# Context prepared by groups of four, weights laid out by the host, and a shorter scale chain in a two-layer attention and feed-forward kernel

### What is the reference?

```python
x = x + L0_xattn(ctx_768, _layernorm(x), mask, ...)   # 2 heads, keys from context and from x
x = x + L0_ffn(_layernorm(x), ...)                    # ternary weights, 8-bit activations, inner 512
x = x + L1_xattn(_layernorm(x), ctx_768, ...)         # 1 head, keys from context alone
x = x + L1_ffn(_layernorm(x), ...)                    # 4-bit blocks of weights, 16-bit activations, inner 384

# in L0_xattn:
xn, ln = layernorm(context), layernorm(x)
q = ln @ Wq.T
kv = concatenate([xn @ Wkv.T, ln @ Wlkv.T], axis=1)
# q and k: rmsnorm by head; softmax over 77 + 128 masked keys; @ v; @ Wo.T + bo

# in L0_ffn, each weight:  scale = 1 / clip(mean(|w|), 1e-5);  clip(round(w * scale), -1, 1) / scale

# in L1_ffn, on whole tensors:
def act_qdq(x):
    scale = maximum(max(abs(x)) / 32767, 1e-12)
    return clip(round(x / scale), -32768, 32767) * scale
```

### What was edited?

The context is normalised and transposed by groups of four items: two groups ahead of the pipeline, the group n + 2 or n + 3 within round n. The host hands over the first attention's weights and the ternary feed-forward weights already transposed, and all vectors as one table, so the transposes and copies of these weights fall away (GpSimd writes the rounded ternary weights straight to their place). The moments of `x` are taken by groups of four as well. VectorE's maxima over the last feed-forward's weights stand in three places between the rounds. In the last feed-forward the scale and its inverse are worked out from columns prepared earlier, and the last gate maximum is taken in three parts.

```diff
 sync:
+            for g, (a, b) in enumerate(((0, GT), (GT, 2 * GT))):
+                sp.dma_start(craw[:, a:b, 0:DC], A["ctx_768"][a:b]...).then_inc(sig(f"ctx{g}_loaded"), 16)
+            sp.dma_start(table[:], A["vectors"]).then_inc(sig("vectors_loaded"), 16)
...
 gpsimd:
+            pool.memset(craw[:, :, DC:DC + 1], 1.0).then_inc(sig("pool_set"), 1)
+            pool.wait_ge(sig("pool_set"), 1)
+            pool.affine_select(out=ident[:], ...).then_inc(sig("consts_ready"), 1)
+            pool.memset(first_row[:], 0.0)
+            pool.memset(penalty[:], 0.0)
...
-                pool.tensor_scalar(tern[i], w, 1.0, None, ALU.min).then_inc(sig("tern_ready"), 1)
+                pool.tensor_scalar(rounded[i], w, 1.0, None, ALU.min).then_inc(sig("tern_ready"), 1)
 tensor:
-            tp(PS[0][:, 0:128], wq_n[:], ident[:])
-            tp(PS[0][:, 128:256], wo_n[:], ident[:])
...
-            for k in range(CB):
...
-                for b in bs:
-                    last = tp(PS[(3 + k) % 8][0:DC + 1, (b - 6 * k) * SC:(b - 6 * k + 1) * SC],
-                              craw[:, b, :], ident[0:SC, 0:SC])
+            def context_transposed(m):
+                pe.wait_ge(sig("ctx_scaled"), m + 1)
+                if m >= 2:
+                    pe.wait_ge(sig("vc_copied"), m - 1)
+                for j in range(GT):
+                    last = tp((bS[0] if m == 1 else bA[2])[0:DC + 1, j * SC:(j + 1) * SC], craw[:, m * GT + j, :],
+                              ident[0:SC, 0:SC])
+                last.then_inc(sig("cT_bank_ready"), 1)
...
 stream_keys(m):
+                pe.wait_ge(sig("cT_ready"), min(m + 2, NG))
 step(n):
                 x_transposed(n + 1)
+                if 0 <= n < NG - 2:
+                    context_transposed(n + 2)
...
-            def tern_transposed(i):
...
 scalar:
+            for g in range(2):
+                act.dma_start(X[:, g * GT:(g + 1) * GT, :], ...).then_inc(sig(f"x{g}_loaded"), 16)
+                act.dma_start((w0T, wkvT)[g][:], A[("w0T", "wkvT")[g]]).then_inc(sig("w0_loaded"), 16)
...
+            def context_squares(m):
+                g = slice(m * GT, (m + 1) * GT)
+                act.wait_ge(sig("ctx_centred"), m + 1)
+                f(csq[:, g, :], craw[:, g, 0:DC], ACT.Square).then_inc(sig("csq_ready"), 1)
...
+            def context_copied(m):
+                act.wait_ge(sig("cT_bank_ready"), m + 1)
+                f(cT[:, m * CTOK:(m + 1) * CTOK], (bS[0] if m == 1 else bA[2])[0:DC + 1, 0:CTOK], ACT.Copy
+                  ).then_inc(sig("cT_ready"), 1)
...
 step(n):
+                    if n + 2 < NG:
+                        log = context_log(n + 2)
                     exponentials(n - 1, 2)
+                    if n + 2 < NG:
+                        context_inverse(n + 2, log)
...
                 normalised_T(n + 1)
+                if 0 <= n < NG - 2:
+                    context_copied(n + 2)
...
+                if n + 3 < NG:
+                    context_squares(n + 3)
+                    first_inverse_deviation(n + 3)
+                if n == 0:
+                    weights_summed()
...
-            def tern_copy(i):
...
 vector, context:
+            def context_centred(m):
+                g = slice(m * GT, (m + 1) * GT)
+                dve.wait_ge(sig(f"ctx{min(m, 2)}_loaded"), 16)
+                small(nc.vector.tensor_reduce(cmean[:, g], craw[:, g, 0:DC], AX.X, ALU.add))
+                small(nc.vector.tensor_scalar(cmean[:, g], cmean[:, g], 1.0 / DC, None, ALU.mult))
+                nc.vector.tensor_tensor(craw[:, g, 0:DC], craw[:, g, 0:DC],
+                                        cmean[:, g].unsqueeze(2).to_broadcast([SC, GT, DC]), ALU.subtract
+                                        ).then_inc(sig("ctx_centred"), 1)
...
 vector, step(n):
                     queries_mean_square(n)
+                    if n + 2 < NG:
+                        context_sum(n + 2)
...
+                    if n + 2 < NG:
+                        context_scaled(n + 2)
                     score_max(n, 0)
                     score_bias(n, 0)
...
+                if n + 3 < NG:
+                    context_centred(n + 3)
+                    load_moments(n + 3)
...
 vector, ahead of the rounds and between them:
+            context_centred(0)
+            context_centred(1)
+            context_sum(0)
+            load_moments(0)
+            context_scaled(0)
+            context_sum(1)
+            normalise(0)
...
+            context_affine(0)
+            context_scaled(1)
+            load_moments(1)
...
-            for n in range(-2, 2):
-                step(n)
-            dve.wait_ge(sig("wf1_loaded"), 16 * 3)
+            step(-1)
+            step(0)
+            dve.wait_ge(sig("wf1_loaded"), 16 * 3)
+            block_max(0)
+            block_max(1)
+            step(1)
+            block_max(2)
...
+            step(2)
             dve.wait_ge(sig("wsum_ready"), 1)
...
 vector, last feed-forward:
+            def unit_columns(unit, inverse):
+                if inverse is None:
+                    small(v.reciprocal(col(22), col(unit)))
+                    inverse = 22
+                v.tensor_scalar(col(FLOOR[unit]), col(inverse), 1e-12, None, ALU.mult)
+                small(v.tensor_scalar(col(STEP[unit]), col(unit), 1.0 / QMAX, None, ALU.mult))
...
             def scale_of(c, k, unit):
-                small(v.tensor_scalar(col(c), amax[:, k:k + 1], unit, 1.0 / QMAX, ALU.mult, ALU.mult))
-                small(v.tensor_scalar(col(c), col(c), 1e-12, None, ALU.max))
-                small(v.reciprocal(col(c + 1), col(c)))
-                return v.tensor_scalar(col(c + 1), col(c + 1), unit, None, ALU.mult)
+                v.tensor_scalar(col(c + 1), amax[:, k:k + 1], 1.0 / QMAX, col(FLOOR[unit]), ALU.mult, ALU.max
+                                ).then_inc(sig("dve_step"), 1)
+                steps[0] += 1
+                v.tensor_scalar(col(c), amax[:, k:k + 1], col(STEP[unit]), 1e-12, ALU.mult, ALU.max)
+                dve.wait_ge(sig("dve_step"), steps[0])
+                return v.reciprocal(col(c + 1), col(c + 1))
...
-            f1_gate_max(NG - 1)
+            for c in range(F1C):
+                dve.wait_ge(sig("f1_g_copied"), F1C * (NG - 1) + (c + 1))
+                last = v.tensor_reduce(hmaxs[:, NG - 1 + c:NG + c], GATE[:, c, (NG - 1) * TOK:NG * TOK], AX.X, ALU.max,
+                                       apply_absolute_value=True)
...
 host:
+    given["w0T"] = _np.concatenate([inputs["L0_xattn_" + w].T for w in ("Wq", "Wo", "Wlkv")], axis=1)
+    given["wkvT"] = inputs["L0_xattn_Wkv"].T
+    for v, w in (("wg0T", "gate"), ("wu0T", "up"), ("wd0T", "down")):
+        given[v] = inputs["L0_ffn_w_" + w].T
```

More of the change, by code:

```diff
@@ L83, in fused_blocks @@
         dev_consts = sb("dev_consts", [128, 3, GT])
[L85 to L90, removed]
+        table = sb("table", [128, N_VEC + 2 * D])
+        vec = {name: table[0:n, i:i + 1] for i, (name, n) in enumerate(_VECTORS)}
+        bo_all = table[:, N_VEC:N_VEC + 2 * D].rearrange("p (i d) -> p i d", i=2)
         g_head = sb("g_head", [128, HEADS])
         eps_col = sb("eps_col", [128, 2])
[L93 to L102, removed]
+        w0T = sb("w0T", [D, 4 * D])
+        wqT, woT, wlkvT = w0T[:, 0:D], w0T[:, D:2 * D], w0T[:, 2 * D:4 * D]
         wkvT = sb("wkvT", [DC, 2 * D])
@@ L287, in _ @@
[L287 to L295, removed]
@@ L297, in _ @@
-            for v in sorted(vec):
-                if not v.startswith(("qn", "kn")):
-                    sp.dma_start(vec[v][:], A[v].rearrange("(p a) -> p a", a=1)).then_inc(sig("vectors_loaded"), 16)
+            for g, (a, b) in enumerate(((0, GT), (GT, 2 * GT))):
+                sp.dma_start(craw[:, a:b, 0:DC], A["ctx_768"][a:b].rearrange("b s d -> s b d")
+                             ).then_inc(sig(f"ctx{g}_loaded"), 16)
+            sp.dma_start(table[:], A["vectors"]).then_inc(sig("vectors_loaded"), 16)
@@ L303, in _ @@
[L303 to L307, removed]
+                             ).then_inc(sig(f"x{2 * g}_loaded"), 16)
@@ L308, in _ @@
+            for t, name in ((wg_n, "wg0T"), (wu_n, "wu0T")):
+                sp.dma_start(t.rearrange("p c i -> p (c i)"), A[name]).then_inc(sig("wf0_loaded"), 16)
+            sp.dma_start(wd_n, A["wd0T"].rearrange("(c p) i -> p c i", p=128)).then_inc(sig("wf0_loaded"), 16)
             for t, name in ((wg1_n, "L1_ffn_w_gate"), (wu1_n, "L1_ffn_w_up")):
@@ L363, in _ @@
             terns = (wg_n, wu_n, wd_n)
+            rounded = [w[:].rearrange("p (c i) -> p c i", c=F0C) for w in (wgT, wuT)] + [wdT[:]]
             pool.wait_ge(sig("binv_ready"), 1)
@@ L860, in _ @@
             pe.wait_ge(sig("x_added"), NG)
-            pe.wait_ge(sig("wT_copied"), 2)
+            pe.wait_ge(sig("qms_ready"), NG)
+            pe.wait_ge(sig("vc_copied"), NG)
+            pe.wait_ge(sig("tern_ready"), 2)
             gate_up(0, 0, 0)
@@ L1103, in first_inverse_deviation @@
```

(180 more changed lines are left out.)

182 lines of the change are left out of this document (40 added, 142 removed).

### What does the profiler show before the change?

How to read it: one execution, slowest core, us unless ns; L and a number is a source line. 1 busy time by engine, 2 the same in 40 slices (tenths; PEclk the granted TensorE clock), 3 DMA queues, 4 the chain that set the end, 5 groups by cost and what they waited for, 6 DMA issues and landing times.

```text
span 439.0 us, 6502 instructions
## 1 busy us (share of the span) xinstructions
PE 306.6 (70%) x2018; PEld 206.5 (47%) x2027; DVE 349.0 (79%) x893; ACT 310.1 (71%) x604; POOL 117.8 (27%) x143
## 2 busy tenths in 40 slices
PE   0488897999999964756676799878998500000896
PEld 0355674766777732433443478764443100000496
DVE  5965778987876878799887678985887999999963
ACT  1377785787779666698777956987879995683270
POOL 2030008951012353334484399100000001000000
PEclk9999998999999988597657899998999955555799
DMA  6460000000000000000000000000000000000033
GB/s 167 111 180 2 0 1 2 1 1 1 1 2 2 2 0 2 0 2 0 0 2 1 0 2 1 2 0 1 1 0 0 0 0 1 0 0 0 0 98 97
DMA packets 16185, 7.54 MB, mean 17 GB/s; under 512 B 4948, under 2 KB 16022, under 8 KB 16151
## 3 DMA queue, kind: packets, MB, share of 16 engines
q1 hardware_dynamic: 15111, 6.59, 5.8%
q10 hardware_dynamic: 1040, 0.52, 0.4%
HBM read 5.02 MB, written 2.10 MB: 16 GB/s over the span
## 4 chain that ended last, share of the span: by engine, by line
PE 46%; DVE 24%; issue 15%; ACT 12%; POOL 1%; DMA 1%; POOLq 0%; ACTq 0%; DVEq 0%
PE bank L1021 6%; PE bank L1047 5%; PE bank L608 3%; ACT arena L1296 3%; DVE umaxs L2117 2%; DVE arena L2134 2%; PE bank L640 2%; ACT arena L1305 2%; PE bank L626 2%; PE bank L545 2%; DVE scratch L1827 2%; DVE bst L1704 1%; PE bank L764 1%; DVE scratch L2128 1%; PE bank L589 1%
## 5 line engine op out<-in xcount | busy, mean ns | idle before, releaser
L1054 PE MATMUL bank<-wgT,wuT 128*128 128x512 bf16 x15 | 4.9, 495 | 57.6 <-DVE arena L2170 57.6
L1529 ACT ACTIVATE scratch<-arena,magic_cols,scales 128x1536 f32<-128x1536 f32 x14 | 23.0, 1663 | 23.8 <-DVE scales L2072 9.9
L479 POOL PARTITION_ALL_REDUCE amax<-pmax x5 | 3.3, 653 | 131.5 <-DVE pmax L2158 40.1
L1178 ACT ACTIVATE arena<-bank,arena 128x205 f32<-128x205 f32 x64 | 32.6, 522 | 0.7 <-DVE arena L1664 0.6
L749 PE MATMUL bank<-ident,arena 128*128 128x128 f16 x128 | 15.3, 257 | 22.7 <-ACT arena L1296 22.1
L1054 PEld LDWEIGHTS bank<-wgT,wuT 128*128 128x128 bf16 x16 | 1.9, 121 | 60.9 <-issue 60.2
L1288 ACT ACTIVATE arena<-bank,arena 128x512 f32<-128x512 f32 x32 | 21.8, 684 | 11.7 <-PE bank L732 11.6
L1486 ACT ACTIVATE arena<-bank 128x512 f32<-128x512 f32 x48 | 26.7, 592 | 4.7 <-PE bank L1021 4.7
L1296 ACT ACTIVATE arena<-scratch,magic_cols,arena 128x512 f16<-128x512 f32 x32 | 24.2, 805 | 3.1 <-DVE arena L1845 3.1
L1021 PE MATMUL bank<-XT,wu1T 128*128 128x512 f32 x48 | 21.8, 601 | 5.5 <-ACT arena L1486 5.5
L749 PEld LDWEIGHTS bank<-ident,arena 128*128 128x128 f16 x128 | 9.0, 112 | 32.0 <-ACT arena L1296 31.3
(11 more groups left out here) (267 smaller groups left out, 1047.6 us busy)
## 6 DMA issues: line engine op xcount, KB each, us to landing
out_x<-X SPq DMA_DIRECT2D x8, 256.0 KB, 2.3
X<-in_x SPq DMA_DIRECT2D x3, 512.0 KB, 5.6
X<-in_x ACTq DMA_DIRECT2D x1, 512.0 KB, 5.4
arena<-in_ctx SPq DMA_DIRECT2D x2, 231.0 KB
arena<-in_ctx SPq DMA_DIRECT2D x1, 462.0 KB
XT<-in_L_ffn_w_gate SPq DMA_DIRECT2D x1, 256.0 KB, 5.2
XT<-in_L_ffn_w_up SPq DMA_DIRECT2D x1, 256.0 KB, 5.4
XT<-in_L_ffn_w_down SPq DMA_DIRECT2D x1, 256.0 KB, 5.4
```

The lines of the kernel that those rows point to most:

```text
L1178: last = f(P[j % 2][:, h, :], bS[h][:, (j % 2) * KEYS:(j % 2 + 1) * KEYS], ACT.Exp, bias=nb[:, j, h:h + 1], scale=fq[s][:, j, h:h + 1], ac ...
L1529: f(tmp[s], GATE[:, :, bass.ds(n * TOK, TOK)], ACT.Identity, bias=MC, scale=scale).then_inc(sig(name), 1)
```

### How fast was the old version?

| | before |
|---|---|
| time, median of three | 442.31 us |
| profiled execution | 440.84 us, span 439.0 us |
| TensorE busy | 306.6 us, 70% |
| VectorE busy | 349.0 us, 79% |
| ScalarE busy | 310.1 us, 71% |
| GpSimd busy | 117.8 us, 27% |
| chain that ended last | PE 46%, DVE 24%, issue 15%, ACT 12% |

### What happened to the run time?

Run time went up by 1.1%.

The kernel became slower by about 1.1%: 447.01 us against 442.32 us (medians of nine runs each), a ratio of 1.011 with a 95% interval of 1.0072 to 1.0148. The profiled execution took 445.63 us, its span is 443.7 us. Executions of one kernel differ by some us and in TensorE's mean granted clock (the changed kernel took 443.99 us at 0.860 and 450.06 us at 0.835), so medians are compared, and a trace stands for its own execution alone.

A forecast was written before the change was run, and what follows sets the result against it. The opening was taken as bound by serial context preparation, with TensorE busy without a gap in steady rounds. Sum: 442.3 - 14 (start) + 4.5 (rounds) - 1 (ternary transposes) - 2.5 (last feed-forward) = 429.3 us; predicted 429, range 421 to 437.

The forecast's parts named there:

- what the rounds give back: Pipelined rounds: the other six context groups' work moves in, charged 0.8 to 2 us a round in five; net loss about 4.5 us.
- this way to the other side: Context hops between VectorE, ScalarE and TensorE stall each round over 3 us; 18 us or more lost, near 446 us; slower 0.03.
- The start: Ahead of the rounds: only two groups of four prepared, first context keys at about 13 us instead of 27.44, 14 us gained.
- The identity: GpSimd's select that the first transposes need: tried some 2.4 us earlier, taken at 10 us instead of 12.41.
- The second full round: The round of 17.4 us with 14.82 us of TensorE: should shrink by 1 us as the weight work is spread out.
- The tail: Dropped ternary transposes, about 1 us, and the last feed-forward's gate maximum and scale steps, together 2.5 us gained.
- the ternary transposes: Transposes of the ternary feed-forward weights: dropping them gives about 1 us.
- the scale chain: Last feed-forward: scale steps of about 0.2 us each lose two per scale; with the split gate maximum 2.5 us gained.
- Splitting the last gate maximum: Last feed-forward: the 1.75 us maximum splits into three, two thirds hidden behind the copies; with the scale steps 2.5 us.

### Why was the prediction wrong?

**Forecast and outcome.** Forecast were 429 us, 13 us less than before; measured were 447.01 us, 4.7 us more. Between the two profiled executions the sum is 11.8 us gained at the start, 18.3 us lost in the rounds, 1.8 us gained behind them.

**The main cause.** The rounds, counted from the first context-key product to the eighth, took 120.2 us instead of 101.9 (full rounds are numbered from the second product on; what lies before it is the lead-in). Preparing the context by groups put a chain of hand-overs (centre, square, sum, logarithm, scale, transpose, copy, affine step) between VectorE, ScalarE and TensorE into the rounds, ahead of the round's own work in the queues. VectorE centres the context and takes the moments before the keys' mean square, for which TensorE and ScalarE wait; ScalarE takes the context's logarithm before the softmax exponentials, and that waits for VectorE. With the context done ahead of the rounds again and all else kept, the rounds fell from 120.2 to 99.3 us and the time to 442.18 us. With centring and moments left out and the logarithm freed of its wait, the rounds took 103.2 us and the kernel 429.13 us. Centring and moments left out alone gave 436.66 us, the free logarithm alone a median of 443.56 us, with a wide spread (436.08 to 446.55).

**The step that failed: what the rounds give back.** The prediction took VectorE's 3.1 us of spare time in a steady round as room for about 3.3 us of new work, and charged 0.8 to 2 us a round in five rounds, 4.5 us net with the weight work spread out, near the low end of the 3 to 9 us that this charge gives. The rounds lost 18.3 us. Spare time counts only where it lies. In that steady round VectorE waited in several places: 1.05 us ahead of the residual, 0.79 ahead of the context's norms, 0.15 and 0.33 ahead of the scores, and only 0.66 ahead of the keys' mean square. The kernel before:

```profile
122.53 0.69 DVE L1642 TENSOR_SCALAR arena<-bank 128x512 f32<-128x512 f32 x1 [0.66 <-PE bank L560]
```

It is there that 2.42 us of centring and moments were put (71.58 to 74.00 us of the changed kernel), and TensorE waited 1.75 us behind them in the third full round and 2.68 in the fourth. The same instructions moved behind the residual took 440.54 us instead of 447.01.

The prediction did name this way to the other side: hops that stall every round by over 3 us, 18 us or more given back and an end near 446 us, with chances of 0.02 for same and 0.03 for slower. The total came so, though not evenly: the lead-in to the first full round lost 1.0 us, the six full rounds 5.2, 0.4, 4.3, 4.6, 2.5 and 0.4. That the end agrees as well is partly luck: with 18 us the prediction's own sum gives 442.8, and the rest came from start and tail, which gained less than forecast.

**The clock was left out.** The prediction priced TensorE's work at the clock of the steady rounds. Over the rounds of the changed kernel the granted clock stood at half (1.2 GHz) for 20.5 us, and for 3.4 us before. The longest stretch of it is in the third full round: TensorE was busy for 2.25 of the 4 us from 72 us on, its clock fell to half near 75.5 us and stayed there until about 85.7, with TensorE busy all the time. The Trainium skill, in "TensorE: Matmul & The Clock Gate", section "HAM oscillation — how this bites in real kernels", describes waits, there for DMA, that send the clock down so that the next batch starts cold; the trace agrees here, with 0.50 behind a wait of 1.75 us, but not in the fourth full round, with 1.00 behind a wait of 2.68 us. So which wait brings the half clock stays open.

How much of the 18.3 us is clock and how much idle time is only worked out from the trace: 7.4 us more idle and 10.9 us more busy, of which 3.6 are new transposes. No run was made to part the two. With the logarithm freed alone, one execution comes near it: TensorE still waited 5.0 us for the keys' mean square (6.1 in the changed kernel), but was at half clock for 3.4 us only, and the rounds took 109.3 us.

**The start: right in kind, over 2 us too high.** Forecast were first keys at 13 us, 14 us earlier; they came at 15.64, 11.8 us earlier. The identity, which the prediction saw as the limit, came at 11.35 us instead of the 10 assumed: trying the select earlier moved its end by only 1.1 us, its wait grew from 8.76 to 10.27 us. The rest of the 2.6 us, about 1.3, went behind it: the affine step of the first group (1.15 us from 13.12), the scaling of the second group after it (14.19 us), and its transposes (14.91 us), which stand ahead of the first keys in TensorE's queue.

**The second full round: wrong.** It was to shrink by 1 us since the weight work is spread out; from one context-key product to the next it took 17.72 us, and 17.32 before. The first full round, which received ScalarE's weight sums (1.84 us on the chain of waits), two block maxima (1.0 us) and its share of the context, went from 12.92 to 18.09 us. But the weight work is not the cause. With the context prepared ahead of the rounds again it is still in them, and the first full round then takes 13.98 us and the second 15.09: the shrinking was there, 2.2 us of it, and the context's work took it back.

**The tail: right in kind, half in size.** 3.5 us were forecast for the ternary transposes and the scale chain; the part behind the rounds gained 1.8 us. From the end of the pipelined rounds to the last feed-forward it is 157.9 us instead of 158.3, so in these two executions the transposes gave 0.4 and not 1. The last feed-forward, from its first products to the end of the span, is 135.2 us (443.7 less 308.5) instead of 136.6 (439.0 less 302.4): 1.4 and not 2.5. A scale now takes 1.07 us from the partitions' maximum to its end instead of 1.50, which saves 0.4 us where it lies on the path. Splitting the last gate maximum was to hide two thirds of its 1.75 us. It hid none: the three parts take 1.86 us without a gap, since VectorE comes to them straight from the maximum before; what went is the wait of 0.64 us that stood ahead of it.

### What carries over to other kernels?

Work that is moved from a serial start into a pipeline is free only if it lands where its engine waits, and for no longer than it waits there; before pricing it by spare time, look in the timeline for who waits behind the place where it is queued, on each engine that it touches. A short instruction whose input comes from another engine (here a 0.30 us logarithm that waited 8.5 us in all) held the exponentials behind it, so it belongs after the work that others wait for. And allow for a lower clock behind a stall of TensorE, as a range: behind one wait of 1.75 us came some 10 us at half clock, behind one of 2.68 us none.

### What was not expected of the hardware?

- A wait of TensorE of 1.75 us was followed by some 10 us at half clock (75.5 to 85.7 us), though TensorE was busy for all of that time; a wait of 2.68 us at the same place, one round on, was followed by none. In the kernel before, a wait of 2.50 us (ahead of 68.40 us) was followed by 3.4 us.
- GpSimd's select of the identity started at 12.41 us with 8.76 us of unexplained wait, and at 11.35 us with 10.27 us, when it was tried about 2.6 us earlier. Issuing it sooner hardly made it sooner.
- While GpSimd added the output bias (from 91.88 us, 4.55 us for four), VectorE's 77x4 multiplication took 1.01 us and its centring 1.40 us, instead of 0.17 and 0.55:

```profile
93.03 1.01 DVE L1516 TENSOR_SCALAR arena<-arena 77x4 f32<-77x4 f32 x1
94.08 1.40 DVE L1517 TENSOR_TENSOR arena<-arena 77x384 f32<-77x384 f32 x1
```

  The Trainium skill, in "SBUF — State Buffer", section "Who interferes with whom", says that a VectorE instruction with two SBUF inputs, or one in a two-port mode, contends with GpSimd for a shared pair of ports. The centring has two inputs and agrees; whether the multiplication ran in such a mode no row shows. Together the two took 1.7 us longer, in the fourth full round. The sum over the context just before them (from 92.48 us) took 0.52 us, no longer than elsewhere.
